# Group sums of a normalised double convolution: one 128x128 product replaced by two turns on 64x64 parts, and a bound taken from a 32x32 transposition on DVE

## The chip, the cores and the metric

The program runs on one core of a Trainium2 chip. The metric is the device time in microseconds (us) of one execution. The engines are TensorE (PE, whose weight loads are listed as PEld), VectorE (DVE), ScalarE (ACT), GpSimd (POOL) and SyncE (SP), which issues the transfers.

## The reference

The input x is 8 images of 32 channels of 128x128 in float32. Two layers follow, each a residual:

```python
x = x + _L0_conv_ref(_gn(x), L0_conv_weight, L0_conv_bias, 1, 1)
x = x + _L1_conv_ref(_gn(x), L1_conv_weight, L1_conv_bias)
```

`_gn` is a group normalisation with 16 groups of two channels: mean and variance over the two channels and all pixels, `(g - m) / sqrt(s + 1e-5)`. The first convolution is done by FFT in the reference and cropped, so that only a quarter of its output sees non-zero data; the rest of its output is the bias alone. The second is an ordinary 3x3 convolution with padding 1. Both map 32 channels to 32.

## The kernel before

**Layout.** An image is held as 2x2 cells: its 32 channels times the four pixel positions in a cell are the 128 lanes, and 65x65 cells are the elements of a lane (the tile `x`, five buffers). So a 3x3 convolution is four shifted matrix products of 128x128. PE is run as four parts of 64x64. Two of them on a diagonal form a set; a product of 128x128 needs both sets, and each set is given its own stream of work: one *round* is a pair of 64x64 matmuls, one for each half of the output lanes. A *turn* is all rounds of one job on one set; a *job* is 8 output rows of the second convolution (8 jobs for each image) or a third of the first convolution's region (3 jobs), with one PSUM bank, and has two turns.

**Numbers.** The first convolution of images 0 to 2 and the second of image 0 run in float32. The others split the operand into two float16 numbers (`hi`, `lo`, for the first convolution both in `hl`) and the weights too (`w_hi`, `w_lo`), and take the three products hi*hi, hi*lo and lo*hi. So that the weights stay in range, each image has a power of two by which they are shrunk (`shrink`) and the output is grown again (`unscale1`). That power comes from the largest spread of the residual's values.

**Normalisation.** For each image and each of the two layers (kind 0 and 1) DVE takes statistics of pieces (BN_STATS), aggregates them (BN_AGGR) into mean and variance of a lane (`mvs`), and turns the variance into a second moment; this is done on DVE for image 0 and on POOL for the others (`moments_of`, its last instruction is L470). PE sums over lanes: `group_sums` multiplies by a 128x128 matrix that has 1/8 for lanes of one group (L940, two columns), and for the second layer of images 1 to 7 also by a matrix of ones (L942, one column), whose result bounds the residual. ACT copies the group sums out of PSUM (L737; DVE for image 0), POOL or DVE works out mean and reciprocal deviation (`rstd`). For the bound ACT takes a square root of the sum over all lanes (`top`, L743), DVE keeps its exponent (`power`, L682), POOL derives the scales (`guard`, from L888), DVE scales the weights (`scale_weights`), and POOL adds the residual's identity to their centre (`fold`, last instruction L907), which the second convolution waits for.

**Order.** `work_order` is a planner which runs before the program is built: with a table of durations (`TIME`) it places every item on its engine and every round of PE on one of the two sets (`sets`), and the program then issues each engine's instructions in that order. Nothing is reordered on the chip: an instruction that waits holds all that stand behind it on its engine. A turn's second half of a job is placed `REST`, 400 ns of the plan, behind the first, since PE waits for the first turn's semaphore. Where PE has no work at the start, `keep_warm` issues products of zeros (L953).

The group sums stand in this order as a point of their own, with no time on either set. `sums_free` makes PE wait until the sums before have been read. All sums go to one PSUM bank, `psg`.

## Time and profile before

| | |
|---|---|
| median of 3 runs | 215.45 us (215.18 to 215.84) |
| profiled execution | 215.36 us |
| its span, first to last instruction | 213.6 us |
| PE busy | 206.9 us (97%) |
| DVE, ACT, POOL busy | 141.4, 123.8, 99.6 us |
| group sums on PE (L940) | 16, two records each |
| sums over all lanes (L942) | 7, two records each |

The profile counts an engine as busy while an instruction is recorded on it, and matmuls overlap, so PE's 97% says only that PE hardly ever stood without work. A float32 matmul leaves two records. The time between starts of matmuls on one set says more than their durations, which contain the way through the array. The profiled execution is longer than its span by 215.36 - 213.6 = 1.76 us.

### The profile page before, as it was taken

What the parts mean: (1) busy time and instruction counts of PE and PEld (TensorE: products, weight loads), DVE (VectorE), ACT (ScalarE), POOL (GpSimd) and SP (SyncE); (2) the same over time, 40 slices, a digit from 0 to 9 for tenths busy, and PEclk for the clock granted to TensorE, in tenths of its full rate; (3) what the DMA queues carried; (4) which work ended last, traced back from release to release, by engine and by line L of the source; (5) the groups of instructions that cost most, each with busy time, mean ns of one, the idle gap of its engine ahead of it and who ended that gap; (6) DMA issues with size and microseconds to landing.
All of it is one profiled execution on the core that took longest, in us unless ns stands there. A gap on an engine that the chain in (4) does not pass through costs nothing.

```text
span 213.6 us, 7498 instructions
## 1 busy us (share of the span) xinstructions
PE 206.9 (97%) x3099; PEld 126.3 (59%) x3099; DVE 141.4 (66%) x300; ACT 123.8 (58%) x156; POOL 99.6 (47%) x332
## 2 busy tenths in 40 slices
PE   7999999999999999999999999999999999999991
PEld 2445447535533776675656787776677785555550
DVE  2887889959997698968888878453774664162000
ACT  2001000033178956968897578878896887797322
POOL 6012401353873474758785775187637634600000
PEclk9999999999999999999999999999999999999998
DMA  6989990004032788860694433721360436436337
GB/s 232 412 302 387 403 392 22 0 2 101 0 103 49 277 277 284 315 211 6 249 311 114 159 75 98 199 61 47 101 201 0 103 101 199 101 98 199 101 98 196
DMA packets 12369, 35.18 MB, mean 165 GB/s; under 512 B 2288, under 2 KB 2544, under 8 KB 12336
## 3 DMA queue, kind: packets, MB, share of 16 engines
q1 hardware_dynamic: 12336, 34.71, 50.3%
q8 instruction: 24, 0.39, 0.7%
q14 instruction: 9, 0.07, 0.1%
HBM read 17.93 MB, written 16.78 MB: 162 GB/s over the span
## 4 chain that ended last, share of the span: by engine, by line
PE 86%; SPq 5%; issue 3%; DMA 3%; ACTq 0%; POOL 0%; ACT 0%
PE acc L1017 81%; DMA x<-x 3%; PE acc L953 2%; SPq L514 2%; PE psg L940 2%; SPq L531 1%; PE psg L942 1%; ACTq L384 0%; SPq L543 0%; PE psg L949 0%; SPq L541 0%; SPq L532 0%; SPq L540 0%; SPq L533 0%; SPq L539 0%
## 5 line engine op out<-in xcount | busy, mean ns | idle before, releaser
L1017 PE MATMUL acc<-lo,w_hi 64*64 64x512 f16 x672 | 79.3, 379 | 0.0
L1017 PE MATMUL acc<-hi,w_hi 64*64 64x512 f16 x672 | 77.6, 379 | 0.0
L1017 PE MATMUL acc<-hi,w_lo 64*64 64x512 f16 x672 | 77.0, 379 | 0.0
L787 ACT ACTIVATE stage<-acc,out_bias,unscale 128x512 f32<-128x512 f32 x56 | 42.1, 772 | 23.5 <-PE acc L1017 23.3
L706 DVE SCALAR_TENSOR_TENSOR lo<-x,rstd,hi 128x1040 f16<-128x1040 f32 (+1 forms) x28 | 36.5, 1307 | 22.2 <-ACT hi L773 22.1
L598 DVE BATCH_NORM_STATS2 bn<-x 128x6 f32<-128x374 f32 (+6 forms) x88 | 43.5, 546 | 5.4 <-DMA x<-x 5.1
L1017 PEld LDWEIGHTS acc<-hi,w_hi 64*64 64x64 f16 x672 | 33.5, 107 | 11.8
L1017 PEld LDWEIGHTS acc<-lo,w_hi 64*64 64x64 f16 x672 | 33.7, 107 | 11.4
L1017 PEld LDWEIGHTS acc<-hi,w_lo 64*64 64x64 f16 x672 | 33.1, 107 | 11.8
L1017 PE MATMUL acc<-hl,w_hi 64*64 64x374 f16 (+1 forms) x360 | 38.1, 328 | 0.0
L765 ACT ACTIVATE x<-x,neg_mean 128x1040 f32<-128x1040 f32 (+1 forms) x28 | 32.5, 1169 | 4.1 <-DVE x L700 4.1
L773 ACT ACTIVATE hi<-x,rstd 128x1040 f16<-128x1040 f32 (+1 forms) x28 | 32.7, 1173 | 0.8 <-POOL rstd L501 0.6
L1017 PE MATMUL acc<-x,w_whole 64*64 64x512 f32 x192 | 26.7, 594 | 0.0
L1017 PE MATMUL acc<-op,w_base 64*64 64x374 f32 (+1 forms) x216 | 24.3, 486 | 0.6 <-issue 0.6
L953 PE MATMUL acc<-zeros 128*128 128x512 bf16 x85 | 21.8, 419 | 1.2 <-DVE zeros L721 1.2
L1017 PEld LDWEIGHTS acc<-hl,w_hi 64*64 64x64 f16 x360 | 19.1, 106 | 5.2 <-issue 0.6
L1017 PE MATMUL acc<-hl,w_lo 64*64 64x374 f16 (+1 forms) x180 | 20.1, 327 | 0.0
L1017 PEld LDWEIGHTS acc<-op,w_base 64*64 64x64 f32 x216 | 13.5, 132 | 8.4 <-issue 4.1
L737 ACT ACTIVATE grouped<-psg 128x2 f32<-128x2 f32 x14 | 2.4, 169 | 27.6 <-PE psg L940 25.5
L953 PEld LDWEIGHTS acc<-zeros 128*128 128x128 bf16 x85 | 8.9, 108 | 12.9 <-issue 4.3
L614 DVE SCALAR_TENSOR_TENSOR x<-acc,unscale,x 128x374 f32<-128x374 f32 (+1 forms) x15 | 9.3, 617 | 9.5 <-PE acc L1017 9.5
L1017 PEld LDWEIGHTS acc<-x,w_whole 64*64 64x64 f32 x192 | 8.7, 132 | 9.5 <-issue 8.3
(119 smaller groups left out, 210.9 us busy)
## 6 DMA issues: line engine op xcount, KB each, us to landing
out<-stage SPq DMA_DIRECT2D x39, 256.0 KB, 3.1
x<-x SPq DMA_DIRECT2D x8, 715.0 KB, 7.2
x<-x SPq DMA_DIRECT2D x8, 552.5 KB, 9.3
x<-x SPq DMA_DIRECT2D x8, 455.0 KB, 8.0
out<-stage SPq DMA_DIRECT2D x7, 512.0 KB, 2.6
x<-x SPq DMA_DIRECT2D x8, 390.0 KB, 5.3
out<-stage SPq DMA_DIRECT2D x22, 128.0 KB, 2.4
w_base<-w SPq DMA_DIRECT2D x1, 256.0 KB, 9.3
```

Of the source, the lines that this page charges most:

```text
L514: sp.dma_start(xs[n % XB][:, r0:r1, :].rearrange("p y x -> p (y x)"), x[n, :, r0 * SIDE:r1 * SIDE]).then_inc(x_in[n % XB][q], 16)
L531: sp.dma_start(unit[H * a:H * a + H, k, :], ident[H * a:H * a + H, col:col + Q]).then_inc(small_in, 16)
L598: done(nc.vector.bn_stats(bn[n % XB][:, k, :], xs[n % XB][:, r0:r0 + rows, c0:c0 + cols]))
L614: nc.vector.scalar_tensor_tensor(area, psum, FFT_SCALE if whole(0, n) else unscale0[:, 0:1], area, ALU.mult, ALU.add).then_inc(added, 1)
L706: nc.vector.scalar_tensor_tensor(lo1[n % 2][:, r0:r0 + rows, :], xs[n % XB][:, r0:r0 + rows, :], rstd[1][n][:, 0:1], hi1[n % 2][:, r0:r0 + ...
L737: nc.scalar.activation(grouped[kind][n][:], psg[:, 2 * kind:2 * kind + 2], ACT.Identity, scale=PAD_K).then_inc(copied[kind], 1)
L765: nc.scalar.activation(area, area, ACT.Identity, bias=neg_mean[1][n][:, 0:1]).then_inc(d1_ready, 1)
L773: nc.scalar.activation(hi1[n % 2][:, r0:r0 + rows, :], xs[n % XB][:, r0:r0 + rows, :], ACT.Identity, scale=rstd[1][n][:, 0:1]).then_inc(hi ...
L787: nc.scalar.activation(to, acc[:, bank, :], ACT.Identity, bias=out_bias[n][:, 0:1], scale=unscale1[n][:, 0:1]).then_inc(evicted, 1)
L940: ins = nc.tensor.matmul(psg[:, 2 * kind:2 * kind + 2], group[:], mvs[kind][n][:], start=True, stop=True)
L953: nc.tensor.matmul(acc[:, BANKS - 1, :], zeros[:, 0:P], zeros[:], start=True, stop=True)
L1017: mm = nc.tensor.matmul(acc[H * j:H * j + H, turn.bank, 0:rows * cols].rearrange("p (y x) -> p y x", x=cols), w[lanes, col:col + H], rhs[l ...
```

## The change

`group_sums` no longer issues one 128x128 product. For images 1 to 7 the sum is done in two halves, each a pair of 64x64 matmuls on one set, which accumulate in the same two columns of PSUM. The second half stands `REST` behind the first in the plan and waits for the first's semaphore (`halves_summed`). Image 0 keeps the full product. The planner now adds 200 ns to both sets for each sum (`SUM_TIME`), so that its order is another from the start on; some sources were added that keep the parts of an image in order.

The product with ones and ACT's `top` are gone. DVE transposes the group sums of the second moment in blocks of 32x32 (the column is read 32 times over), takes the maximum of each lane's 32 numbers, and makes the power from that. The power is thus one of the largest group and no longer of all lanes' sum; `guard` takes the constants that belong to it. The table entry for `power` rises from 155 to 600.

```diff
@@
+SUM_TIME = 200.0
-TIME = dict(... power=155 ...)
+TIME = dict(... power=600 ...)
@@ work_order
-            item(n, ("top", n), "act", 300, ("copy", 1, n))
-            item(n, ("power", n), "dve", TIME["power"], ("top", n), *after(("power",), n, WHOLE[1]))
+            item(n, ("power", n), "dve", TIME["power"], ("copy", 1, n), *after(("power",), n, WHOLE[1]))
...
-                what, *args = name
                 rounds.append((start, -1, name, 0))
-                reader = ("scale", *args) if what == "wsum" else ("top" if args[0] and not whole(1, args[1]) else "copy", *args[1 if args[0] and not whole(1, args[1]) else 0:])
+                what, *args = name
+                if by_halves(name):
+                    rounds.append((start + REST, -1, name, 1))
+                for d in range(2):
+                    sets[d] = max(sets[d], start) + SUM_TIME
+                reader = ("scale" if what == "wsum" else "copy", *args)
@@ DVE
             def power_of_two(n):
-                dve.wait_ge(topped, n + 1 - WHOLE[1])
-                nc.vector.tensor_scalar(power[n][:].bitcast(I32), top[n][:].bitcast(I32), EXPONENT, None,
+                dve.wait_ge(copied[1], n + 1)
+                step(nc.vector.transpose(spread[:], grouped[1][n][:, 1:2].to_broadcast([P, Q])))
+                step(nc.vector.tensor_reduce(most[:], spread[:], AXIS.X, ALU.max))
+                nc.vector.tensor_scalar(power[n][:].bitcast(I32), most[:].bitcast(I32), 1, EXPONENT, ALU.logical_shift_right,
                                         ALU.bitwise_and).then_inc(power_ready, 1)
+                dve.wait_ge(power_ready, n + 1 - WHOLE[1])
@@ ACT
-            def top_of(n):
-                act.wait_ge(copied[1], n + 1)
-                nc.scalar.activation(top[n][:], psg[:, 4:5], ACT.Sqrt, scale=4.0 * PAD_K).then_inc(topped, 1)
@@ POOL, guard
-                done(nc.gpsimd.tensor_scalar(limit[:], power[n][:], bound[:, 1:2], None, ALU.max))
+                done(nc.gpsimd.tensor_scalar(limit[:], power[n][:], HALF_BIAS, least[:, 0:1], ALU.mult, ALU.max))
@@ PE
-                ins = nc.tensor.matmul(psg[:, 2 * kind:2 * kind + 2], group[:], mvs[kind][n][:], start=True, stop=True)
-                if kind and not whole(1, n):
-                    ins = nc.tensor.matmul(psg[:, 4:5], ones[:], mvs[kind][n][:, 1:2], start=True, stop=True)
-                ins.then_inc(sums[kind], 1)
+                if not by_halves(("sums", kind, n)):
+                    nc.tensor.matmul(to, group[:], moving[:], start=True, stop=True).then_inc(sums[kind], 2)
+                    return
+                if half == 1:
+                    pe.wait_ge(halves_summed[kind], 2 * (n + 1 - EARLY))
+                for j in range(2):
+                    lanes, outs = slice(H * (j ^ half), H * (j ^ half) + H), slice(H * j, H * j + H)
+                    nc.tensor.matmul(to[outs, :], group[lanes, outs], moving[lanes, :], start=half == 0,
+                                     stop=half == 1).then_inc(sums[kind] if half else halves_summed[kind], 1)
```

What moves, at three places. On PE, the sum of image 5's first layer (`mvs_5`), in the middle of the float16 stage; `x2` is one round, before:

```order
L1017 MATMUL acc<-hi_0,w_hi 64x512 x4
L1017 MATMUL acc<-hi_0,w_lo 64x512 x2
L1017 MATMUL acc<-hi_0,w_hi 64x512 x2
L940 MATMUL psg<-mvs_5,group 128x2
L1017 MATMUL acc<-hi_0,w_lo 64x512 x4
L1017 MATMUL acc<-lo_0,w_hi 64x512 x2
L1017 MATMUL acc<-hi_0,w_lo 64x512 x2
```

and now:

```order
L1041 MATMUL acc<-hi_0,w_lo 64x512 x6
L966 MATMUL psg<-mvs_5,group 64x2 x2
L1041 MATMUL acc<-hi_0,w_lo 64x512 x2
L1041 MATMUL acc<-lo_0,w_hi 64x512 x2
L1041 MATMUL acc<-hi_0,w_lo 64x512 x2
L1041 MATMUL acc<-lo_0,w_hi 64x512 x2
L966 MATMUL psg<-mvs_5,group 64x2 x2
L1041 MATMUL acc<-hi_0,w_lo 64x512 x2
```

The one product of 128x128 has become two halves with four rounds between them, two for each set. Of the 14 divided sums, ten stand in the float16 stage like this one, with three to five rounds between their halves.

On PE, the sum of image 3's first layer, in the float32 stage, before:

```order
L1017 MATMUL acc<-x,w_whole 64x512 x2
L1017 MATMUL acc<-op_2,w_base 64x374 x4
L1017 MATMUL acc<-x,w_whole 64x512 x2
L1017 MATMUL acc<-op_2,w_base 64x374 x2
L940 MATMUL psg<-mvs_3,group 128x2
L1017 MATMUL acc<-x,w_whole 64x512 x34
L1017 MATMUL acc<-hl_1,w_hi 64x408 x4
```

and now:

```order
L1041 MATMUL acc<-op_2,w_base 64x374 x2
L1041 MATMUL acc<-op_2,w_base 64x408 x2
L1041 MATMUL acc<-op_2,w_base 64x374 x2
L1041 MATMUL acc<-x,w_whole 64x512 x2
L966 MATMUL psg<-mvs_3,group 64x2 x4
L1041 MATMUL acc<-op_2,w_base 64x374 x2
L1041 MATMUL acc<-x,w_whole 64x512 x2
L1041 MATMUL acc<-op_2,w_base 64x374 x2
```

Here both halves stand in one row (`x4`), with nothing between them. The sum of image 1's first layer does the same, at the start of the program; the other two in float32 (image 2's first layer, image 1's second) have two rounds and one between the halves.

On DVE, near the start, from the aggregation of image 1's first layer (`mvs_1`) to the residual additions of image 0 (`x<-acc,x`) and their statistics, before:

```order
L602 BN_AGGR mvs_1<-bn 128x2
L598 BN_STATS bn<-x 128x6 x2
L614 SCALAR_TENSOR_TENSOR x<-acc,x 128x12x34
L614 SCALAR_TENSOR_TENSOR x<-acc,x 128x11x34
L624 MEMSET x 64x34
L625 MEMSET x 32x11
L626 MEMSET x 32x12
L630 BN_STATS bn<-x 128x6
L625 MEMSET x 32x11
L626 MEMSET x 32x11
L630 BN_STATS bn<-x 128x6
L598 BN_STATS bn<-x 128x6
```

and now:

```order
L621 BN_AGGR mvs_1<-bn 128x2
L617 BN_STATS bn<-x 128x6 x3
L633 SCALAR_TENSOR_TENSOR x<-acc,x 128x12x34
L633 SCALAR_TENSOR_TENSOR x<-acc,x 128x11x34
L643 MEMSET x 64x34
L644 MEMSET x 32x11
L645 MEMSET x 32x12
L649 BN_STATS bn<-x 128x6
L644 MEMSET x 32x11
L645 MEMSET x 32x11
L649 BN_STATS bn<-x 128x6
L617 BN_STATS bn<-x 128x6
```

One more BN_STATS, of image 2, stands ahead of the two additions. The rows that follow, up to the pass which writes image 1's first operand (`op_1`), are the same on both sides, so between this aggregation and the pass stand ten BN_STATS where there were nine. Behind that pass one BN_STATS fewer stands ahead of image 0's `fold`.

## Rows read from the trace of the kernel before

**Rows 1.** The page: span, busy time, TensorE clock, the chain by line.
```profile
span 213.6 us, 7498 instructions
PE 206.9 (97%) x3099; PEld 126.3 (59%) x3099; DVE 141.4 (66%) x300; ACT 123.8 (58%) x156; POOL 99.6 (47%) x332
...
PEclk9999999999999999999999999999999999999998
...
PE acc L1017 81%; DMA x<-x 3%; PE acc L953 2%; SPq L514 2%; PE psg L940 2%; SPq L531 1%; PE psg L942 1%; ACTq L384 0%; SPq L543 0%; PE psg L949 0%; SPq L541 0%; SPq L532 0%; SPq L540 0%; SPq L533 0%; SPq L539 0%
```

**Rows 2.** The chain that ended last: start us, us, what.
```profile
31.61 0.60 issue
32.20 8.85 PE acc L1017 x84
...
177.91 30.42 PE acc L1017 x552
```

**Rows 3.** Timeline of PE, one sum: start, us, engine, line, operation.
```profile
115.74 0.34 PE L1017 MATMUL acc<-hl,w_hi 64*64 64x408 f16 x1
...
115.96 0.38 PE L1017 MATMUL acc<-hi,w_hi 64*64 64x512 f16 x2
116.28 0.38 PE L940 MATMUL psg<-mvs,group 128*128 128x2 f32 x2
116.59 0.41 PE L1017 MATMUL acc<-hi,w_hi 64*64 64x512 f16 x2
```

**Rows 4.** Timeline of PE, a sum with the product of ones.
```profile
81.00 0.38 PE L1017 MATMUL acc<-hi,w_hi 64*64 64x512 f16 x2
81.02 0.38 PE L1017 MATMUL acc<-lo,w_hi 64*64 64x512 f16 x2
81.33 0.38 PE L940 MATMUL psg<-mvs,group 128*128 128x2 f32 x2
81.58 0.36 PE L942 MATMUL psg<-mvs,ones 128*128 128x1 f32 x2
81.87 0.41 PE L1017 MATMUL acc<-hi,w_hi 64*64 64x512 f16 x4
```

**Rows 5.** PE and its weight loads by form: busy us, mean ns; idle before.
```profile
L940 PE MATMUL psg<-mvs,group 128*128 128x2 f32 x32 | 5.9, 255 | 0.3 <-POOL mvs L470 0.3
...
L1017 PEld LDWEIGHTS acc<-lo,w_hi 64*64 64x64 f16 x672 | 33.7, 107 | 11.4
...
L1017 PEld LDWEIGHTS acc<-op,w_base 64*64 64x64 f32 x216 | 13.5, 132 | 8.4 <-issue 4.1 <-DVE op L661 0.8 <-PE acc L1017 0.2
...
L940 PEld LDWEIGHTS psg<-mvs,group 128*128 128x128 f32 x32 | 4.9, 188 | 7.1 <-issue 5.8 <-POOL mvs L470 0.9 <-DVE mvs L470 0.2
```

**Rows 6.** Timeline of DVE near the start.
```profile
28.43 0.53 DVE L598 BATCH_NORM_STATS2 bn<-x 128x6 f32<-128x374 f32 x1
28.99 0.45 DVE L602 BATCH_NORM_AGGREGATE mvs<-bn 128x2 f32<-128x66 f32 x1
...
30.72 0.88 DVE L655 TENSOR_SCALAR op<-x,neg_mean,rstd 128x1156 f32<-128x1156 f32 x1
...
36.71 0.29 DVE L677 SCALAR_TENSOR_TENSOR w_whole<-unit,dev,w_base 128x64 f32<-128x64 f32 x1
```

**Rows 7.** Timeline of PE, image 0's second convolution begins.
```profile
37.59 0.62 PE L1017 MATMUL acc<-x,w_whole 64*64 64x512 f32 x2
```

**Rows 8.** The instructions on the tile top: duration ns min/median/max, first and last start.
```profile
L743 ACT ACTIVATE top<-psg x7: 163/171/178, 51.0 to 178.3; 128x1 f32<-128x1 f32 x7
L682 DVE TENSOR_SCALAR power<-top x7: 142/147/155, 56.5 to 178.6; 128x1 int32<-128x1 int32 x7
```

**Rows 9.** Timeline of POOL and of PE, image 6's sum of the second layer.
```profile
158.81 0.19 POOL L470 TENSOR_TENSOR mvs<-mvs,square 128x1 f32<-128x1 f32 x1
...
159.41 0.38 PE L940 MATMUL psg<-mvs,group 128*128 128x2 f32 x2
```

**Rows 10.** Timeline of POOL and of PE, image 3's second convolution begins.
```profile
110.45 1.20 POOL L907 TENSOR_TENSOR w_lo<-mixed,w_hi 128x64 f16<-128x64 f32 x1
...
112.48 0.38 PE L1017 MATMUL acc<-hi,w_hi 64*64 64x512 f16 x2
```

More of the change, by code:

```diff
@@ L31 @@
 LEAST = 2.0 ** -16
+LEAST_LIMIT = 2.0 ** -7
 FFT_SCALE = 1.0 / 256.0
@@ L99, in whole, with by_halves @@
     return n < WHOLE[conv]
+def by_halves(name):
+    return name[0] == "sums" and name[2] >= EARLY
 def steps_of(job, delta):
@@ L191, in work_order @@
             if whole(0, n):
-                item(n, ("op0", n, p), "dve", one_pass("dve", rows * REG) + TIME["edges"]["dve"], ("means", 0, n), ("rstd", 0, n))
+                item(n, ("op0", n, p), "dve", one_pass("dve", rows * REG) + TIME["edges"]["dve"], ("means", 0, n), ("rstd", 0, n),
+                     *([("op0", n, p - 1)] if p else []))
                 continue
@@ L425, in conv_blocks @@
         root, gain, neg_mean, var, rstd = [by_kind(name) for name in ("root", "gain", "neg_mean", "var", "rstd")]
-        out_bias, top, power, unscale1, shrink = [each(name) for name in ("out_bias", "top", "power", "unscale1", "shrink")]
+        out_bias, power, unscale1, shrink = [each(name) for name in ("out_bias", "power", "unscale1", "shrink")]
+        spread, most, least, table_in = sb("spread", [P, Q]), sb("most", [P, 1]), sb("least", [P, 1]), sb("root_table", [P, 1])
         limit, inverse = sb("limit", [P, 1]), sb("inverse", [P, 1])
         dev = each("dev")
-        zeros = sb("zeros", [P, 512], mybir.dt.bfloat16)
+        zeros = sb("zeros", [P, 512], BF16)
         stage = sb("stage", [P, CH1 // 2, 2 * 512])
@@ L443, in conv_blocks @@
             for name in ("aggregated", "moments", "sums", "copied", "centred", "var_ready", "root_ready", "rstd_ready")]
-        topped, power_ready = sem("topped"), sem("power_ready")
+        halves_summed = [sem(f"halves_summed_{kind}") for kind in range(2)]
+        power_ready = sem("power_ready")
         w_sum_read, biases_ready = sem("w_sum_read"), sem("biases_ready")
@@ L635, in copy @@
             def copy(kind, n):
-                dve.wait_ge(sums[kind], n + 1)
+                dve.wait_ge(sums[kind], 2 * n + 2)
                 nc.vector.tensor_scalar(grouped[kind][n][:], psg[:, 2 * kind:2 * kind + 2], PAD_K, None,
@@ L799, in _ @@
             act.wait_ge(zeros_ready, 1)
[L800 to L801 removed]
+            nc.scalar.activation(table_in[:], zeros[:, 0:1], ACT.Identity)
+            does = dict(whi=weight_high, copy=copy, d0=centre0, hi0=high0, d1=centre1, hi1=high1, evict=evict, base=weight_copy)
             for what, *args in order["act"]:
@@ L929, in sums_free, with group_sums @@
                         pe.wait_ge(copied[kind], n + 1)
[L930 to L931 removed]
             sums_written = []
[L935 to L943 removed]
+            def group_sums(kind, n, half):
+                to, moving = psg[:, 2 * kind:2 * kind + 2], mvs[kind][n]
+                if half == 0:
+                    pe.wait_ge(moments[kind], n + 1)
+                    pe.wait_ge(group_in, 16)
+                    sums_free()
+                    sums_written.append(("sums", kind, n))
+                if not by_halves(("sums", kind, n)):
[7 more added lines that the diff above has]
+                                     stop=half == 1).then_inc(sums[kind] if half else halves_summed[kind], 1)
             def weight_sum(c):
```

26 lines of the change are left out of this document (11 added, 15 removed).

## The prediction, made before the changed kernel was run

> **What bounds the kernel now.** I read the page first. PE is busy for 206.9 of 213.6 us, at full clock from beginning to end, and 81% of the chain that ended last is PE's convolution line; DVE stands at 66%, ACT at 58%, POOL at 47% [rows 1]. A busy share doesn't prove a bound, so I went through the chain in order of time: after 0.60 us without a releaser it enters PE at 32.20 us and doesn't leave it again before the last products [rows 2]. Whatever stops both sets of 64x64 parts between 32 and 208 us therefore lengthens the program one for one, and what runs beside PE costs nothing until PE has to wait for it.
>
> Then I asked how full PE is there. The last stretch holds 552 matmuls of 512 columns in 30.42 us [rows 2]; four run at once, so a set gets a new one every 30.42 / 552 x 4 = 0.220 us. That stretch contains some thirty turns with their semaphore waits, and they cost nothing that can be seen. What interrupts this pace is the group sums.
>
> **What a sum costs before.** In the timeline of PE around one sum, the last matmuls of one set start at 115.74 us (408 columns; their record is 0.04 us shorter than one of 512, so the next was due after 0.18, at 115.92) and those of the other at 115.96, the next due at 116.18. The sum starts at 116.28, and both sets go on at 116.59 [rows 3]. Each set stands still from its due time: 0.67 and 0.41 us, 0.54 on average. Of this 0.31 is from the sum's start to the next matmul; 0.10 is between the later set's due time and the sum; the rest is the earlier set waiting for the later one. Where the product with ones follows, the due times are 81.22 and 81.24, and work resumes at 81.87 [rows 4]: 0.64 us, of which 0.54 from the sum's start. So the ones cost 0.54 - 0.31 = 0.23 us each. The time from due to sum is (0.36 + 0.10 + 0.11 + 0.09) / 4 = 0.165 us on average of these four. A sum alone costs 0.31 + 0.165 = 0.475, one with ones 0.705. Image 1's first sum falls in the start, where PE has nothing to do anyway; left are six alone and seven with ones: 6 x 0.475 + 7 x 0.705 = 7.8 us.
>
> **What the halves cost.** No row shows a 64x64 product of two columns. From below: the two passes of the float32 product and nothing for the weights, about what remains of a pass when its weight load is taken off. The two records of a full sum together last 0.38 and one lasts 0.255 [rows 3, 5], so the passes start 0.125 apart. A float32 weight load lasts 188 ns at 128 columns and 132 ns at 64 [rows 5]: 56 ns for 64 columns, 112 for 128. A pass thus takes its weights' 112 ns and some 15 to 20 more. Two bare passes are 0.04 us; that is the lower end for a half. Step by step the half's second pass follows the first after 56 + 20 ns, and the convolution's next matmul follows after its own weights, 132 - 107 = 25 ns for 64 float16 columns [rows 5], and 20 more: 0.12 us, 0.13 with rounding, for which its set stands still. The nearest row, and the upper end for a half, is the full sum, 0.475.
>
> The other set needn't stop, but PE's queue is in order: a round of it that stands behind the half can't start before the half. If the sets are well apart, a sum costs each set 0.13 once, so 0.13 us in all; if they run in step, each half holds both, 0.26. I take 0.19 for each of the ten sums in the float16 stage: 1.9 us. Three more lie in the float32 stage, where a round of 512 columns lasts four times as long and a half that waits for its set holds the other for longer. I take 0.4 for image 2's first and image 1's second. For image 3's first, whose halves stand together, the second half must wait until the first has come through the array: one pass step and one record, 0.08 + 0.255, then the second half's own 0.13 and a little for the semaphore, 0.6 in all. In sum 1.9 + 0.8 + 0.6 = 3.3 us against 7.8: a gain of 4.5 us.
>
> At this point two rules of the Trainium skill speak. The page "TensorEngine Tiling (Array Packing)", section "Instruction Overhead", says that each matmul costs about 60 cycles, so that one of a single column takes as long as one of 60, and that one should not tile for a dimension which is small already. It would make a half two passes of 25 ns, an estimate from that page at 2.4 GHz, and ten sums at 0.05 to 0.1 us would leave the forecast about 1 us lower. It counts no weight load; the 0.125 us between passes in the row is five times its figure, so I stay with the row. The page "TensorE: Matmul & The Clock Gate", section "The cost: per-tile semaphore tail", speaks against the change: it puts 26 ns on each increment, and a half has two where the whole sum had one. Spread over 28 halves this would be an estimate of 0.7 us more if it were paid by PE's pace, but it names latency; no run here shows it.
>
> **Latency.** The first half's result stays in PSUM until the second is in, about 0.44 us (two rounds of 0.22) plus a half later than before, so `copied` and all behind it come some 0.5 us later. `power` no longer waits for ACT's `top` (0.171) and is three DVE instructions instead of one of 0.147 [rows 8]. Transposition and maximum have no row; from below I take nothing, from above a BN_STATS of 0.53 each [rows 6], and since they have 32 elements a lane I take the 0.15 of the smallest instruction. The path to `fold` grows by 0.3 - 0.17 = 0.13 us plus the half's 0.5. What waits behind it on DVE are the edges, low parts and statistics of other images; what waits for `fold` is the next convolution. The tightest place is image 3: `fold` ends at 110.45 + 1.20 = 111.65 and PE's first matmul with it starts at 112.48, 0.83 us of room [rows 10]. The new order lets POOL do image 5's deviation before image 3's means there, in time that it now waits. I count nothing for `fold`. Seven `top` less (1.2 us) help ACT, 14 DVE instructions more cost DVE 2 of its 72 idle us; neither is on the path.
>
> **The start.** DVE works without a pause up to the pass at 30.72 us which PE waits for [rows 6], and the new order puts one BN_STATS more ahead of it. One follows the last at 28.99 - 28.43, less the wait of the aggregation for it, so 0.48 us. PE's start at 32.20 moves by that. But image 0's second convolution waits for DVE's `fold` at 36.71 + 0.29 = 37.00 and starts at 37.59 [rows 6, 7], and ahead of this `fold` one BN_STATS fewer stands: that point stays, and part of the delay is taken out of PE's wait there. Bounds 0 and 0.5; I take 0.3.
>
> **Sums that now come too late.** Before, PE ran behind the plan, since the plan gave sums no time, and found `mvs` ready. The room is small in places: image 6's second moments end at 159.00, its sum starts at 159.41 [rows 9]. With PE faster some of this is eaten. Its producers start from PE's results too and move forward with it, so I take 0.5 us over the program, bounds 0 and 2.
>
> **Sum.** 215.36 - 4.5 + 0.3 + 0.5 = 211.66 us, against the profiled execution's own time. The median of the runs is 0.09 higher: 211.75, and I say 211.7.
>
> **Rivals.**
> (a) *The supply takes over.* PE gets faster but POOL and DVE set the pace between the sums. Then image 6's second sum can come at most 0.41 us earlier [rows 9], and behind it only two sums are saved, 2 x (0.705 - 0.19) = 1.03: 215.45 - 0.41 - 1.03 = 214.0. For it: the 0.41 and 0.83 us of room. Against it: POOL is busy only 47% and DVE 66%, and everything moves forward together.
> (b) *The halves are nearly free.* At the lower end, 0.04 us each and both hidden in the other set's rounds, with the delay at the start taken back at 37 us and no late sum: 13 x 0.08 = 1.0, so 215.45 - 7.8 + 1.0 = 208.7; with the step for image 3 (0.5) 209.2. For it: weights are loaded beside running matmuls. Against it: the second pass can't load its weights ahead of the first.
> (c) *Slower: the second half's wait stops PE.* The wait on the first half sits in an in-order queue, so both sets run dry at each sum as in image 3's: 0.34 for the first half, 0.13 for the second, and refilling both sets as after a full sum. At 0.7 a sum 13 x 0.7 = 9.1 us, 1.3 more than now, and 0.5 at the start as nothing is taken back: 215.45 + 1.8 = 217.2. It decides from 7.8 / 13 = 0.6 us a sum on. Against it: thirty turns with the same kind of wait in the last stretch cost nothing. For it: there 0.4 us lie between the end of the turn and the wait; here the same 0.4 is counted from the half's start.
> (d) *It does not do what it says*: the sums run as 64x64 but PE drains around them as around a full sum, 0.475 a half, in part of the places; that ends between (a) and (c), near 215.4.
>
> **Chances.** The forecast 0.55, (a) 0.20, (b) 0.13, (c) 0.08, (d) 0.04. Its own range is 210.3 to 213.0. The range for 8 in 10 reaches to (b) and (a): 209.3 to 214.3. A measurement can tell about 0.3%, 0.65 us, from no change. Faster: the forecast, (a) but for a twentieth, and (b), 0.87. Same: the rest of (a) and (d), 0.05. Slower: (c), 0.08.
>
> **What would show it.** In the changed profile the line of the sums should have 64*64 forms with two records a matmul; around one, the set that holds the half should pause some 0.13 us and the other less, with no gap in which nothing starts, and the last stretch should keep 0.220 us. L940's and L942's 3% of the chain should shrink. DVE's pass for image 1 should start at 31.2, PE at 32.7. PE's last matmul should come near 204.5. It is wrong if pauses of 0.3 us or more stand in front of second halves (c), if PE waits for POOL's `mvs` or for ACT's evictions by more than 1 us in all (a), or if new gaps open where I have none.

## The result: 0.5% faster, less than a third of the gain forecast

| | before | changed | ratio, 95% interval |
|---|---|---|---|
| median of 17 runs each | 215.20 us (214.68 to 216.45) | 214.28 us (213.58 to 215.20) | 0.9949 (0.9932 to 0.9965) |
| profiled execution | 215.36 us | 213.82 us | |
| its span | 213.6 us | 212.0 us | |

The ratio is worth 1.1 us; 3.7 were forecast (215.45 to 211.7). The kernel is faster by more than a measurement's uncertainty, and the time lies at the upper end of the range for 8 in 10, 214.3, and outside the forecast's own, 210.3 to 213.0. The page of the changed kernel, to be read against [rows 1] (span, busy time of each engine, the chain that ended last by line):

```profile
span 212.0 us, 7645 instructions
...
PE 202.7 (96%) x3168; PEld 144.1 (68%) x3170; DVE 143.3 (68%) x315; ACT 124.0 (58%) x149; POOL 100.8 (48%) x332
...
PEclk9999999999999999999999999999999999999999
...
PE acc L1041 15%; POOL square L484 1%; POOL square L483 1%; ACTq L399 1%; PE psg L966 0%; POOL mvs L485 0%; POOL mvs L487 0%; POOL mvs L486 0%; ACT stage L805 0%
```

The clock is full as before, and DVE, ACT and POOL are busy within 2 us of before. PE is busy 4.2 us less (206.9 to 202.7) in a span that is only 1.6 us shorter, so it stands still for 2.6 us more. The last line shows where to look: convolutions were 81% of the chain and are 15%, because the chain, followed back from the end, leaves PE at its last group sum and goes into POOL. The view goes back no further than 169.22 us, so the 15% isn't PE's part in the time before. In order of time (start, us, what):

```profile
169.22 2.13 issue
171.35 1.07 POOL square L483
...
172.49 1.19 POOL square L484
...
174.28 0.20 POOL mvs L487
...
174.52 0.22 PE psg L966 x2
...
175.22 31.48 PE acc L1041 x572
```

In [rows 2] nothing but PE stood there. At 174.52 PE starts a sum 0.04 us after POOL has ended the moments, and nothing had run on PE for 0.75 us before: it had been waiting. The view of the waits says how often (engine, line, waited for: us in total, times, longest):

```profile
PE psg L966 <- POOL mvs L487: 2.1, 4, 0.8
```

Before, this was 0.3 us, once, at 23.6 us, ahead of the stretch in which PE is the bound. The pace itself is unchanged: 31.48 us for 572 matmuls is 31.48 / 572 x 4 = 0.220 us for a set.

**A sum for which PE doesn't wait** does what was meant. The timeline of PE around image 7's first sum, which answers [rows 3] and [rows 4]:

```profile
131.16 0.39 PE L1041 MATMUL acc<-hi,w_hi 64*64 64x512 f16 x2
...
131.38 0.38 PE L1041 MATMUL acc<-hi,w_hi 64*64 64x512 f16 x1
...
131.56 0.34 PE L1041 MATMUL acc<-hl,w_hi 64*64 64x408 f16 x2
131.59 0.23 PE L966 MATMUL psg<-mvs,group 64*64 64x2 f32 x4
131.68 0.39 PE L1041 MATMUL acc<-hi,w_hi 64*64 64x512 f16 x2
131.73 0.34 PE L1041 MATMUL acc<-hl,w_hi 64*64 64x408 f16 x2
131.90 0.39 PE L1041 MATMUL acc<-hi,w_hi 64*64 64x512 f16 x2
131.92 0.28 PE L966 MATMUL psg<-mvs,group 64*64 64x2 f32 x4
132.06 0.39 PE L1041 MATMUL acc<-hi,w_hi 64*64 64x512 f16 x2
```

The set with 512 columns starts at 131.16, 131.38 and then, with the half in between, at 131.68 instead of 131.60: 0.08 late. The set with 408 columns (0.18 a round) starts at 131.56 and 131.73 as if nothing were there, and after its own half at 132.06 instead of 131.91: 0.15 late. Each set pays once, 0.12 on average, and neither stops for the other's half.

**A sum for which it waits**, image 4's second, looks so:

```profile
115.57 0.78 PE L1041 MATMUL acc<-hi,w_hi 64*64 64x512 f16 x8
117.02 0.22 PE L966 MATMUL psg<-mvs,group 64*64 64x2 f32 x2 [0.67 <-POOL mvs L487]
117.04 0.41 PE L1041 MATMUL acc<-hi,w_lo 64*64 64x512 f16 x2
117.10 0.20 PE L966 MATMUL psg<-mvs,group 64*64 64x2 f32 x2
```

The bracket is time in which nothing at all ran on PE. That one wait takes more than the halves save at a sum. Such waits stand at image 3's second sum (0.45 us), image 6's first (0.23), image 4's second (0.67) and image 7's second (0.75).

### The profile page after: what moved, and what is told of

Its sections match the earlier page's. It is cut to its first block and busy times, and to the rows that moved or that the text cites. A ratio compares the mean times of both kernels' runs of the same rounds, so it can differ in the third digit from the quotient of the medians.

```text
span 212.0 us, 7645 instructions
## 1 busy us (share of the span) xinstructions
PE 202.7 (96%) x3168; PEld 144.1 (68%) x3170; DVE 143.3 (68%) x315; ACT 124.0 (58%) x149; POOL 100.8 (48%) x332
## 5 line engine op out<-in xcount | busy, mean ns | idle before, releaser
L1041 PE MATMUL acc<-hi,w_lo 64*64 64x512 f16 x672 | 78.4, 379 | 0.0
L1041 PE MATMUL acc<-lo,w_hi 64*64 64x512 f16 x672 | 76.0, 379 | 0.0
L1041 PEld LDWEIGHTS acc<-hi,w_hi 64*64 64x64 f16 x672 | 35.6, 107 | 6.3
L1041 PEld LDWEIGHTS acc<-lo,w_hi 64*64 64x64 f16 x672 | 35.4, 107 | 5.9
L1041 PEld LDWEIGHTS acc<-hi,w_lo 64*64 64x64 f16 x672 | 35.3, 107 | 5.7
L1041 PE MATMUL acc<-x,w_whole 64*64 64x512 f32 x192 | 29.2, 594 | 0.0
L1041 PE MATMUL acc<-op,w_base 64*64 64x408 f32 (+1 forms) x216 | 25.5, 488 | 0.6 <-issue 0.6
L1041 PEld LDWEIGHTS acc<-hl,w_hi 64*64 64x64 f16 x360 | 20.2, 106 | 4.4 <-DVE hl L712 0.2
L977 PE MATMUL acc<-zeros 128*128 128x512 bf16 x84 | 21.7, 419 | 1.4 <-DVE zeros L744 1.2
L977 PEld LDWEIGHTS acc<-zeros 128*128 128x128 bf16 x86 | 9.0, 108 | 13.0 <-issue 4.2
L1041 PEld LDWEIGHTS acc<-x,w_whole 64*64 64x64 f32 x192 | 11.1, 133 | 8.0 <-issue 6.5
```

The lines of the kernel that those rows point to most:

```text
L977: nc.tensor.matmul(acc[:, BANKS - 1, :], zeros[:, 0:P], zeros[:], start=True, stop=True)
L1041: mm = nc.tensor.matmul(acc[H * j:H * j + H, turn.bank, 0:rows * cols].rearrange("p (y x) -> p y x", x=cols), w[lanes, col:col + H], rhs[l ...
```

## Experiments: what the parts are worth

The first four separate the products from the order. "The old order" is the planner of before, to the letter, in the changed program; PE's queue is then that of before but for the sums. Each ratio is against the kernel before, measured beside it.

**Old order, full sums.** Only the products with ones and ACT's `top` are gone, and the bound comes from DVE.

```diff
 def by_halves(name):
-    return name[0] == "sums" and name[2] >= EARLY
+    return False
```

> The kernel before with its own order of instructions kept to the letter; only the products with ones on PE and the square root on ACT are gone, and the bound comes from DVE's transposition and maximum. Theory A (what is late are the sums, which wait for POOL's moments; the cost of the parts is as predicted): seven products with ones at 0.23 us are saved, 1.6 us, so 0.9925 of before, less where the saved time is eaten by the 0.4 us of room in front of two sums. Theory B (the saving on PE is given back elsewhere under any order): under 0.5 us saved.

Measured: 214.05 us, ratio 0.9948 (0.9930 to 0.9966), 1.15 us less than before, between the two theories and nearer to A. The forecast's term for the ones was 7 x 0.23 = 1.6.

**Old order, halves.** As before it, with the halves; in the old planner this takes one line:

```diff
                 rounds.append((start, -1, name, 0))
+                if by_halves(name):
+                    rounds.append((start + REST, -1, name, 1))
```

> As the last one, but with the sums of images 1 to 7 in two halves, the second put in 400 ns of the plan behind the first; every other instruction stands as in the kernel before. It is the whole change without the new order. Theory A: halves cost 0.25 us where they don't wait; 7.8 us of sums become some 3.5, but sums of which the room was 0.4 us (image 6's first layer, image 4's and 6's second) begin to wait, so 2.5 to 4 us are saved, 0.981 to 0.988 of before, and clearly more than the changed kernel's 1.1. Theory B: about the changed kernel's time, 0.995.

Measured: 210.63 us, ratio 0.9787 (0.9763 to 0.9811). This is inside A's band. Without the new order the same products gain 4.6 us, and of the kernels that do the whole computation this is the fastest, faster than the one before and the changed one. Its waits for moments are 0.5 us where the changed kernel has 2.1:

```profile
PE psg L963 <- POOL mvs L484: 0.5, 3, 0.2
```

**New order, full sums**, the changed planner with `by_halves` returning False:

> The changed kernel with the planner's 200 ns for each sum and its order kept as far as it goes, but each sum as one product of 128x128 (no halves, no ones). Theory A: each sum that doesn't wait costs 0.475 instead of 0.25, but PE is slower and the sums are less late, so between the changed kernel and 1.5 us above it: 0.994 to 1.002 of before. Theory B says the halves brought nothing: equal to the changed kernel within 0.3%.

Measured: 218.31 us, ratio 1.0136 (1.0107 to 1.0164): a miss for both theories, since A ended at 1.5 us above the changed kernel and this is 4.0 above it. The halves are thus worth 4.0 us in the new order and 3.4 in the old one. Against the old order with the same products (214.05) the new order costs 4.3 us; with halves it costs 214.28 - 210.63 = 3.65. Both pairs say the same: the products gain, the order takes away.

**Other data.** The changed kernel, but the sums of images 1 to 7 read image 0's moments:

```diff
-                to, moving = psg[:, 2 * kind:2 * kind + 2], mvs[kind][n]
+                to, moving = psg[:, 2 * kind:2 * kind + 2], mvs[kind][0]
...
-                    pe.wait_ge(moments[kind], n + 1)
+                    pe.wait_ge(moments[kind], 1)
```

> The changed kernel, but the sums of images 1 to 7 read image 0's moments, which are there from the start, and don't wait for their own; so the sums of the other images are computed from other numbers. Nothing else moves. Theory A: the waits of five sums for POOL's moments (0.9 + 0.7 + 1.4 + 0.9 + 1.0 = some 4.9 us in the trace of the changed kernel) go, and 3.5 to 5 us are saved against it: 209.5 to 210.8, 0.973 to 0.979 of before. Theory B: the pauses at these places come from the halves themselves and stay, 0.99 to 0.995.

Measured: 212.36 us, ratio 0.9864 (0.9845 to 0.9884): 1.9 us less than the changed kernel, not the 3.5 expected. (The expectation counted 4.9 us in five places; the changed kernel's trace has four waits with 2.1 us in which nothing ran.) With no wait for moments PE comes to another one, which wasn't there before:

```profile
PE acc L1041 <- ACT stage L805: 1.4, 1, 1.4
```

ACT stood 2.21 us waiting for image 6's mean from POOL, so it evicted late the bank that PE needed at 120.42. If the new wait gave back no more than its 1.4 us, the four waits by themselves cost between 1.9 and 1.9 + 1.4 = 3.3 us.

**Old order, other data**, the same edit in the old order:

> The halves in the old order, but the sums of images 1 to 7 read image 0's moments and don't wait for their own (what is computed from them is wrong in value, not in amount). The same edit took 1.9 us from the changed kernel. A (the old order leaves few waits for moments: the two seen, at image 6's first and image 1's... fourth second-layer sum, stand 1.0 and 0.4 us above the others): 1 to 1.4 us less, 209.2 to 209.6. Then the two orders without such waits stand at 212.4 and 209.4, and 3 of the 3.65 us between them are no waits for moments. B (the waits are all that parts the two orders, and their relief in the changed kernel was only moved on): this one stays at 210.6 or gains under 0.3.

Measured: 209.78 us, ratio 0.9758 (0.9718 to 0.9799), 0.85 less than with its own data, just short of A's 1 to 1.4. The interval overlaps with that of the kernel compared (0.9763 to 0.9811), so the 0.85 is uncertain. The old order loses some 0.85 us to such waits and the new one 1.9 to 3.3. They account for 1.05 to 2.45 of the 3.65 us between the two orders; the rest, 1.2 to 2.6, must be something else.

**Where the two orders part** can be read from the profiles. PE's records from 32.3 to 100 us, in the changed kernel and in the old order with halves (length, busy us and records on PE first):

```profile
32.30:100.00 67.70, 67.13 (x984) 47.19 (x988) 58.08 (x134) 38.03 (x48) 38.70 (x123) 1.00 0.40 129
...
32.30:100.00 67.70, 67.56 (x1014) 46.09 (x1014) 59.02 (x137) 37.86 (x48) 39.05 (x123) 1.00 0.41 130
```

The float32 stage is over in both, so a record is worth about 0.220 / 4 = 0.055 us and the changed kernel is 30 records or 1.65 us behind. In the same way it is 11 records (0.6 us) behind at 79 us, before the first of its four waits, 37 (2.0 us) at 120 us and 35 (1.9 us) at 170 us; the last sum adds about 1 us. Between 100 and 120 us it loses hardly more than the old order, which waits at the same two sums, so what parts the two by waits is image 3's second sum and image 7's second. With other data, where no sum waits for its own moments, the new order is 14, 21 and 16 records behind the old one at 79, 90 and 112 us. So 0.8 to 1.1 us of the order's cost are no waits for moments; most of that is there before 80 us. What makes it was not tested, nor how much of it is DVE's extra statistic ahead of image 1's pass (0.45 us).

**The halves by themselves.** Old order with halves, and two more pairs ahead of each first half:

```diff
+                for _ in range(2 * (half == 0)):
+                    for j in range(2):
+                        lanes, outs = slice(H * j, H * j + H), slice(H * j, H * j + H)
+                        nc.tensor.matmul(psg[outs, 16:18], group[lanes, outs], moving[lanes, :], start=True, stop=True)
```

> The halves in the old order (210.6 us), and ahead of each first half two more such pairs of 64x64 products with two columns on the same set, into columns that nobody reads: 28 pairs more, 26 of them behind the start. It measures a half by itself. A (a half takes two passes with their weight loads, and the convolution's weights after it, about 0.13 us; it holds only its own set or, since PE's queue is in order, in the end both): a pair costs 0.10 to 0.14 us, 26 pairs 2.6 to 3.6, so 213.2 to 214.2. B (the weight loads are hidden and a half costs two bare passes of about 0.05): 26 x 0.05 = 1.3, so 211.9. I expect A, 213.9.

Measured: 213.60 us, ratio 0.9912 (0.9892 to 0.9932): 2.97 us for 26 pairs, 0.114 each, inside A's band and far from B. The trace agrees: at image 7's first sum the two extra pairs start at 134.02 us and the half behind them at 134.23, 0.105 a pair. Both extra pairs stand on one set, and their 0.23 a sum delay the whole program. At that sum the other set, which has nothing extra, starts its next matmul at 134.18 instead of 134.08, so a part of the delay reaches it. Whether the program is longer because PE's queue is in order or because each set has its own fixed work was not separated.

**Halves together**, rival (c)'s mechanism made on purpose, both halves at the same place in the old order (`start + REST` becomes `start`):

> e2, but both halves of every sum stand together, so that the second waits for the first with nothing between. It is the slower rival of the prediction by itself. The forecast for one sum of this kind was 0.6 us against 0.19 to 0.26 apart. If that holds, the 12 sums that lose their distance cost 0.34 us more each, 4 us: 214.5 to 215, about 0.998. If PE can hide the wait, equal to e2, 0.979.

Measured: 213.85 us, ratio 0.9937 (0.9915 to 0.9960), 3.2 us more than with the halves apart, 0.27 for each of the 12 sums. That is less than the 0.34 a sum expected if the forecast held, and much more than nothing. One sum of it, PE's timeline:

```profile
132.60 0.17 PE L963 MATMUL psg<-mvs,group 64*64 64x2 f32 x2
...
132.62 0.20 PE L963 MATMUL psg<-mvs,group 64*64 64x2 f32 x2
...
133.09 0.22 PE L963 MATMUL psg<-mvs,group 64*64 64x2 f32 x2
133.10 0.41 PE L1038 MATMUL acc<-lo,w_hi 64*64 64x512 f16 x2
```

Between the halves, from 132.62 to 133.09, only one more pair of a convolution's records starts, at 132.62 and 132.63: the second half waits at the head of the queue until the first has passed. With 400 ns of the plan between them this doesn't happen in the rows of image 7's first sum above.

## Experiments: why the new order costs

**Sums later.** In the changed kernel the sums from image 2 on stand 1000 ns of the plan later in PE's queue.

> The changed kernel, with the sums of images 2 to 7 put 1000 ns of the plan later into PE's queue; the order of all else is kept. e3 showed 1.9 us of waiting for moments. Theory A1 (the sums stand in PE's queue before POOL has their moments, and that is all): most of the waits go, 212.2 to 213.0, 0.986 to 0.990, near e3. Theory A2 (what comes later, since the sum's result is late, holds up PE too): no gain or a loss, 0.993 to 1.0.

Measured: 212.82 us, ratio 0.9885 (0.9864 to 0.9905), 1.5 us less than the changed kernel, in A1's band. Of the waits for moments 0.8 us are left, and two new ones of 0.4 us for ACT appear on PE.

**No time for the sums.** `SUM_TIME` is 0.

> The changed kernel with the planner's 200 ns for a sum set to 0; the order of all engines comes out another once more. e2 (210.6) and the changed kernel (214.3) differ only in the order. Theory P (giving the sums a time in the plan draws them too near to their producers): near e2, 210.5 to 212. Theory C (any other order differs from the tuned one by luck, because POOL's and DVE's durations in the plan are too short, with or without this time): no nearer to e2 than the changed kernel, 213 to 216.

Measured: 213.28 us, ratio 0.9905 (0.9881 to 0.9929). That is 1.0 us less than the changed kernel and in C's band. The 200 ns are not the main culprit; without them the order is a third one, and 2.7 us above the old order.

**Two sums later in the old order.** Image 6's first and image 4's second stand 1300 ns later.

> e2, with two sums put 1300 ns of the plan later in PE's queue: image 6's first layer and image 4's second, which in the trace of e2 started 0.054 us behind POOL's moments, with 1.27 and 0.68 us lost around them where others lose 0.25. Theory A1: 1.0 to 1.4 us less than e2, 209.3 to 209.7, 0.972 to 0.975 of before. Theory A2 (their users are late then): equal to e2 or slower.

Measured: 211.19 us, ratio 0.9808 (0.9780 to 0.9835), no gain, as A2 has it. The two waits are gone, and PE stands 0.69 us at the next sum, image 7's first, at 131.50 us. That a sum which is read later passes its delay on to what needs it would explain this; the chain between was not followed.

**Real durations.** In `TIME` the moments on POOL rise from `(900, 1600)` to `(1500, 2700)`.

> The changed kernel, but the plan's duration of the moments on POOL is raised from 900 and 1600 to 1500 and 2700 ns (what they take at worst beside DVE's long passes), so that the plan puts sums and what feeds them elsewhere: another order of the same items. A (the order costs because the plan believes moments to be ready earlier than they are): 211.5 to 213, at least 1.3 us faster than the changed kernel's 214.3. C (any new order of this planner lands about where the changed one does, since the tuned one was picked among many): 213.3 to 216.

Measured: 213.09 us, ratio 0.9897 (0.9880 to 0.9913), 1.2 less than the changed kernel, and in neither band (A ended at 213, C began at 213.3). No wait for moments is left, but the chain shows what came instead:

```profile
62.72 0.54 PE acc L977 x2
...
70.28 0.75 PE acc L977 x3
```

L977 is `keep_warm`, products of zeros. The plan now sees PE idle at these two places and has it issue them there; in the chain that is 1.3 us. What the kernel would take without them was not measured.

**Without the added sources.** The changed planner, but parts of an image need not follow each other:

```diff
-            item(n, ("lo1", n, p), "dve", 200 + 1.045 * rows * SIDE, ("hi1", n, p), *([("lo1", n, p - 1)] if p else []))
+            item(n, ("lo1", n, p), "dve", 200 + 1.045 * rows * SIDE, ("hi1", n, p))
```

and the same for `op0`, `op1` and `hi1`.

> The changed kernel without the added sources that keep the parts of an image in order, the rest of the plan as changed (200 ns for a sum, 600 for the power). It asks which of the planner's edits spoils the order. A (the sources do): 211 to 212.5. C (the order is one draw of many, whichever of the numbers is touched): 213 to 216, no nearer to 210.6 than the changed kernel by more than 1.3.

Measured: 211.80 us, ratio 0.9840 (0.9825 to 0.9855), 2.5 us less than the changed kernel, in A's band. So of the 3.65 us that the new order costs, 2.5 go with the sources. (Taking out the 200 ns instead gave 1.0 and raising POOL's times 1.2; every such edit makes another order, and the gains can't be added.) Which of the four kinds of sources matters was not tested. PE starts the last sum at 173.92 without a gap ahead of it; the waits at image 3's and image 4's second sum are left, 0.45 and 0.44 us.

**Why the moments are late.** The timelines of DVE and POOL ahead of the last sum, first in the changed kernel (start, us, engine, line, operation):

```profile
170.76 0.45 DVE L621 BATCH_NORM_AGGREGATE mvs<-bn 128x2 f32<-128x66 f32 x1
171.13 2.49 DVE L729 SCALAR_TENSOR_TENSOR lo<-x,rstd,hi 128x1040 f16<-128x1040 f32 x2
...
171.35 1.06 POOL L483 TENSOR_TENSOR square<-mvs,shift 128x1 f32<-128x1 f32 x1 [2.14 <-issue]
172.49 1.18 POOL L484 TENSOR_TENSOR square<-square,mvs 128x1 f32<-128x1 f32 x1
...
174.28 0.19 POOL L487 TENSOR_TENSOR mvs<-mvs,square 128x1 f32<-128x1 f32 x1
```

and in the old order with halves:

```profile
168.67 0.45 DVE L618 BATCH_NORM_AGGREGATE mvs<-bn 128x2 f32<-128x66 f32 x1
169.04 1.24 DVE L726 SCALAR_TENSOR_TENSOR lo<-x,rstd,hi 128x1040 f16<-128x1040 f32 x1
...
169.26 1.06 POOL L480 TENSOR_TENSOR square<-mvs,shift 128x1 f32<-128x1 f32 x1 [2.57 <-issue]
170.40 0.19 POOL L481 TENSOR_TENSOR square<-square,mvs 128x1 f32<-128x1 f32 x1
```

POOL's five operations on one element a lane take 0.19 us each, but one that starts beside a low part (DVE's instruction that writes `lo`) ends when the low part does: 171.35 + 1.06 = 172.41 and 172.49 + 1.18 = 173.67, DVE's two end at about 172.4 and 173.62. The old order has one low part there, ending at 170.28; POOL's first operation ends at 170.32 and the second takes 0.19. A second low part behind the aggregation thus costs the sum 1 us. The kernel without the added sources has one low part there too, and one operation of 1.06 us. In the traces of all 17 kernels, 144 operations of the moments on POOL start beside `lo<-x,rstd,hi`; 139 of them are lengthened and end 0.04 to 0.05 us behind it, and the 280 that start while DVE stands still take 0.19 to 0.20. The Trainium skill states a rule that fits, page "SBUF — State Buffer", section "Who interferes with whom": a DVE instruction with two SBUF inputs contends with a GpSimd instruction that reads SBUF. The low part has two (`x` and `hi`), and the trace agrees also in that POOL's operations keep their 0.19 beside an addition that reads PSUM (DVE 114.54 to 115.17, POOL at 114.75 and 115.02) and beside statistics, with one input (DVE from 116.30, POOL at 116.51 and 116.78). The kernel before has such rows as well:

```profile
116.92 1.20 POOL L470 TENSOR_TENSOR mvs<-mvs,square 128x1 f32<-128x1 f32 x1
```

The rows alone don't prove a cause, so three kernels tested it.

**Low parts held.** Only this one place is changed:

```diff
             def low1(n, p):
                 dve.wait_ge(hi1_ready, place["hi1"][n, p])
+                if (n, p) == (6, 2):
+                    dve.wait_ge(moments[1], 8)
```

> The changed kernel, but DVE's last two low parts of image 6 wait until POOL has image 7's second moments. Their first reader on PE comes over 10 us after they end, so the hold itself costs nothing. Theory P (POOL's small operations stand while DVE runs a low part): the moments take 5 x 0.27 = 1.4 us behind the aggregation instead of 3.3, PE doesn't wait for the last sum any more, and its loss there falls from 1.23 to about 0.25: 1.0 us less, 213.3. Rival Q (POOL is slow there for another reason, as 1.1 us for a first operation after idle time): the moments come no earlier and the time stays at 214.3.

Measured: 213.34 us, ratio 0.9906 (0.9888 to 0.9923): 0.94 us less than the changed kernel, as P has it, by *delaying* an engine's work. All five operations now take 0.19:

```profile
171.21 0.19 POOL L483 TENSOR_TENSOR square<-mvs,shift 128x1 f32<-128x1 f32 x1 [2.14 <-issue]
...
172.28 0.19 POOL L487 TENSOR_TENSOR mvs<-mvs,square 128x1 f32<-128x1 f32 x1
...
172.58 2.52 DVE L731 SCALAR_TENSOR_TENSOR lo<-x,rstd,hi 128x1040 f16<-128x1040 f32 x2 [1.50 <-POOL mvs L487]
```

**More low parts moved**, by changing DVE's order after the planner:

```diff
+    behind(("stat", 7, 8), ("lo1", 3, 2), ("lo1", 3, 3))
+    behind(("stat", 6, 6), ("lo1", 2, 1))
```

> The same, and two more moves in DVE's order alone: image 2's second low part behind one statistic of image 6, and image 3's last two behind four statistics of image 7, so that no low part runs beside the moments of images 3 and 4. Every other engine's order stays. P: the losses at the four sums for which PE waited (0.98, 1.68, 1.18 and 1.23 us in a window of 3 us) fall to the 0.3 to 0.5 of the others: 3.3 us at most; as the kernel with other data lost 1.4 us of that again in a wait for ACT, I expect 1.9 to 3, so 211.3 to 212.4. Q: 214.3, or slower as DVE's low parts come later.

Measured: 213.45 us, ratio 0.9923 (0.9901 to 0.9945), no gain on top of the hold: a miss. The operations do what P says; seven in a row for images 6 and 4 take 0.19 each, from 114.20 to 116.00, where the changed kernel needed 113.31 to 116.97. Yet image 6's first sum still waits, 0.53 us where it was 0.23: the aggregation that feeds it ends later here, so fast operations on POOL are not enough. The low parts also come later and meet what POOL does next, and a new wait stands at image 7's first sum:

```profile
116.80 2.50 DVE L740 SCALAR_TENSOR_TENSOR lo<-x,rstd,hi 128x1040 f16<-128x1040 f32 x2
...
116.90 1.28 POOL L518 TENSOR_SCALAR var<-gain 128x1 f32<-128x1 f32 x1
118.26 1.47 POOL L895 TENSOR_TENSOR root<-var,half 128x1 f32<-128x1 f32 x1
...
131.90 0.22 PE L977 MATMUL psg<-mvs,group 64*64 64x2 f32 x2 [1.04 <-POOL mvs L496]
```

**The same in the old order.**

```diff
+    behind(("stat", 7, 8), ("lo1", 3, 2), ("lo1", 3, 3))
```

> The halves in the old order (210.6), and image 3's last two low parts on DVE behind four statistics of image 7. P: the two waits left there (1.27 and 0.68 us lost around image 6's first and image 4's second sum) go as they did with other data, which gave 0.85: 209.8. Q: 210.6.

Measured: 211.35 us, ratio 0.9813 (0.9796 to 0.9829), 0.7 more than without, though the intervals overlap (0.9763 to 0.9811 without): no gain where 0.85 was expected, a second miss. The two waits are gone as P has it; behind the low parts `power` of image 4 starts at 119.78 instead of 117.75, POOL's `guard`, `fold` and the next moments follow it, and one wait of 0.9 us stands at image 7's first sum:

```profile
PE psg L971 <- POOL mvs L492: 0.9, 1, 0.9
```

In the middle of the program the delay of POOL is only moved; at the end, where that sum is the last, it goes away.

## The prediction, step by step

**The bound: right.** What stops PE between 32 and 208 us lengthens the program: the last sum's wait alone, taken away, gave 0.94 us. The expected end of its matmuls, 204.5, came at 175.22 + 31.48 = 206.70.

**The cost of the sums before, and what the halves save: right in kind, and in number partly by luck.** 4.5 us were forecast for products alone, and the old order with halves gives 215.20 - 210.63 = 4.57. But that kernel still loses some 0.85 us to waits for moments, which the forecast had as a term of their own. Without them the products gain 215.20 - 209.78 = 5.4 us (4.3 to 6.1 by the interval), 0.9 more than the term. The parts err in opposite directions: ones and `top` 1.15 for 1.6; full sums to halves 214.05 - 210.63 = 3.42 (4.3 without the waits) for 13 x 0.475 - 3.3 = 2.9. The halves were priced too high. The 0.19 a sum stood for sets that may run in step; the rows above show each set paying once, 0.12. A pair costs 0.114 for 0.13 forecast, and the weight load 132 ns as taken from [rows 5]:

```profile
L966 PE MATMUL psg<-mvs,group 64*64 64x2 f32 x112 | 7.2, 192 | 2.3 <-POOL mvs L487 2.1
...
L966 PEld LDWEIGHTS psg<-mvs,group 64*64 64x64 f32 x112 | 6.6, 132 | 7.7 <-POOL mvs L487 5.0 <-PE psg L966 0.9
```

The 25 ns a pass that followed from the Trainium skill, page "TensorEngine Tiling (Array Packing)", section "Instruction Overhead", would have given 0.05 a pair, an estimate from that page; 0.114 is over twice that, and the decision to stay with the row held. By the Trainium skill's 26 ns for each increment, page "TensorE: Matmul & The Clock Gate", section "The cost: per-tile semaphore tail", the halves would have cost 0.7 us more than forecast, the prediction's estimate for 28 increments more (the code has 42 more: 1.1, an estimate too); the runs don't agree, as they cost 13 x 0.475 - 3.42 = 2.8, 0.5 less than the 3.3.

**Latency of the bound: nearly right.** 0.15 each was taken for transposition and maximum; they take 0.21 and 0.19, and `power` 0.15 as in [rows 8]:

```profile
96.63 0.21 DVE L702 STREAM_TRANSPOSE spread<-grouped 128x32 f32<-128x32 f32 x1 [1.20 <-ACT grouped L760]
96.87 0.19 DVE L703 TENSOR_REDUCE most<-spread 128x1 f32<-128x32 f32 x1
```

**The start: the step was right, and the two profiles hide it by luck.** +0.48 was worked out for DVE's pass and +0.3 taken. In the profiles the pass starts at 30.81 for 30.72 [rows 6] and PE at 32.30 for 32.20 [rows 2], only +0.1. But the input that DVE had waited for, ahead of the aggregation of image 1's first layer, landed 0.36 us earlier in the changed kernel's execution. From the statistic that follows that landing, the pass comes after 30.81 - 21.44 = 9.37 us for 30.72 - 21.80 = 8.92, so +0.45. In the other profiles the distance is 8.91 to 8.94 with the old order and 9.34 to 9.38 with the new planner, while the landing moves by 1.1 us from one execution to another. Image 0's second convolution stays where it was, counted from the same point: 36.84 - 21.44 = 15.40 for 37.14 - 21.80 = 15.34. (Its first matmul starts at 37.14; [rows 7] shows the second record.) First the row of before, then those of the changed kernel:

```profile
21.80 0.64 DVE L598 BATCH_NORM_STATS2 bn<-x 128x6 f32<-128x455 f32 x1 [1.16 <-DMA x<-x]
...
21.44 0.64 DVE L617 BATCH_NORM_STATS2 bn<-x 128x6 f32<-128x455 f32 x1 [0.84 <-DMA x<-x]
...
30.81 0.88 DVE L674 TENSOR_SCALAR op<-x,neg_mean,rstd 128x1156 f32<-128x1156 f32 x1
```

**The late sums: this step failed.** "Sums that now come too late" took 0.5 us with bounds of 0 and 2, on the argument that the producers of the moments start from PE's results and move forward with it. In its place the runs show that the new order costs 3.65 us: 1.9 to 3.3 us are lost at four sums for which PE waits (the old order loses 0.85 so), and 0.8 to 1.1 us elsewhere, whose cause stays open. The sum was thus, roughly, 5.4 gained by the products for 4.5 forecast, and 4.5 lost to the order and its waits for the 0.8 of the start and the late sums together. The argument looks at how much earlier PE gets and not at what the new order puts between PE's result and the moments. For the last sum that is shown: a second low part on DVE stretches POOL's second operation from 0.19 to 1.18 us, and holding the low parts back gave 0.94 us. For the other three only the rows say so, and the kernel with more low parts moved shows that at image 6's first sum it isn't the whole cause. The view that would have shown it was at hand: DVE's and POOL's order behind each aggregation, beside the rows of before in which an operation of 0.19 takes 1.1 to 1.2 us (the one at 116.92 above; the 1.20 in [rows 10] is another operation, on 64 elements a lane). I had read POOL's long times as given and never asked what makes them long. The one wait that was taken away alone gave 0.94 where its bracket was 0.75; by that ratio the 2.1 us of all four would be 2.6, an estimate.

**The rivals.** (a) named the time, 214.0, and the place, PE waiting for `mvs` by more than 1 us in all; that the time fits is luck, as its reason is wrong: it held the supply to be at its limit, so that image 6's second sum could come only 0.41 earlier than in [rows 9]. The old order's engines, with as much work, deliver in time for 210.63. The supply had the capacity; the order used it badly. (b) fell with the 0.114 a pair. (c)'s mechanism exists and costs 0.27 a sum when the halves stand together, but in the changed kernel only image 1's first, at the start, and image 3's first do. (d) isn't seen: both sets go on around a half.

## What to carry to other kernels

When a change edits a planner, price the order apart from the operation: put the new operation into the old order if that can be built, and if not, compare both orders behind every result that the critical engine will wait for. Here a change worth 4.6 us in the old order lost 3.65 to the new one, and 2.5 of that came back when the sources that only keep parts in sequence were taken out. A wait that is healed by delaying something else is often only moved to what is queued behind the delay: holding the low parts at the end gave 0.94 us and putting the changed kernel's sums later 1.5, three other such moves nothing. When two profiles are compared at the start, take out first how much earlier the input landed in one of them.

## What the runs showed of the hardware beyond that

- An operation of POOL on one element a lane takes 0.19 us, and in the rows shown 1.06 to 1.28 beside DVE's `lo<-x,rstd,hi`; those of the moments end within 0.05 us of it. Held apart, all are 0.19 again.
- A wait at the head of PE's queue is met quickly: PE's sum starts 0.04 us after POOL's last operation has ended (174.48, 174.52), and yet the wait costs more than its bracket (0.94 for 0.75). Why was not tested.
